# One transformer block with routed experts: batch 0 split by halves, later batches and the routing moved into the attention loop

## The chip, the cores and the metric

The kernel runs on one core of a Trainium2 chip. The metric is the device time of one execution in microseconds (us). The core has five engines that run beside each other and meet at semaphores: TensorE (PE, matmuls and transposes), VectorE (DVE), ScalarE (ACT), GpSimd (POOL) and SyncE (SP, here only a queue of DMAs). ACT and POOL issue DMAs too.

## The reference

Input x is 4 x 1024 x 128, in float32. It is normalised over the last axis (no weights), and the result xn goes two ways; both results are added to x.

```
xn = (x - mean) / sqrt(var + 1e-5)
q, k, v = xn @ Wq + bq, xn @ Wk + bk, xn @ Wv + bv        # 16 heads of 8
a = q k^T / sqrt(8) - slope[h] * (1023 - key)             # causal
attention = softmax(a) v @ Wo + bo
top 2 of 8 experts by xn @ Wr, weights = softmax of the two logits
ffn = sum over the two: weight * (silu(xn Wg[e]) * (xn Wu[e])) @ Wd[e] / sqrt(12)
out = x + attention + ffn
```

## The kernel before

**Batches first.** For each of the 4 batches x is normalised (DVE, with a Square pass on ACT), turned by PE (L1042), multiplied by Wr for the logits (L1049), by Wq and Wk in two halves of 512 columns (L1057) and by Wv (L1064). ACT evicts q and k twice (L659), once in float32 and once as bfloat16. DVE (split_queries, L802) and POOL (L546 to L550) then split each q and k into three bfloat16 parts. SP stores the parts in DRAM, 5 DMAs of 256 KB for q and 3 for k (L433), and load(g, hf) (L410) fetches them back with other rows together: a head of 8 columns becomes 72 rows of products of parts, and fixed rows add the ALiBi slope, the negated maximum and the causal edge.

**Routing.** After all batches DVE picks the two experts of each token (top, L848), PE counts them with two matmuls (L1071), and DVE works out the row of each token in a table of slots sorted by expert (L872 to L907). ACT fills that table with padding, 9 DMAs of 520 KB (L668). All this stands in DVE's order ahead of the first maxima.

**Attention loop.** A group g is 4 heads of one batch: 16 groups, in turns of 38 steps. Scores are computed twice. The max pass (chunk, L1076) gives the score blocks with queries in the partitions, in turn over four PSUM banks, and DVE takes the maximum of each (read_chunk, L910). The maxima are turned by PE, negated by ACT (L677), split in three by POOL (split_maxima, L559) and written by SP into a row of the stacks (place_maxima, L445), one call for each half of the queries. Then scores (L1098) gives the scores less their maximum, with keys in the partitions; ACT exponentiates them, POOL clears what lies above the diagonal (L599), and products (L1118) multiplies by v. In the turn of group g, PE alternates chunk(g + 1, i) and scores(g, i + 3), all in the order of the text. The pass of group 0 runs alone, before the loop. The second half's maxima of g are placed in the first steps of turn g and read at step 8 by scores(g, 11).

SP's text in turn g: place_maxima(g, 1), place_maxima(g + 1, 0), in turns 1 to 8 one expert's weights, 3 DMAs of 256 KB, then load(g + 2, 0) and load(g + 2, 1), each behind a wait for the scores that still read the buffer. POOL scatters 4 tiles of tokens a turn into the slots (scatter, L582): three copies, a wait, and an indirect DMA that first waits for the one before it.

**After the loop** come the output projection (L1191) and 71 tiles of slots through their experts in a hardware loop (L1246), an indirect DMA for each back to its tokens, and the final sums (L1023).

Of the kernel before, what the change touches and what calls it, by code (L numbers as in the profile page):

```python
# [8 lines left out]
u32 = mybir.dt.uint32  # L9
# [21 lines left out]
ROW_ZERO = ROW_ONE + PARTS  # L31
ROW_MAX = 99
# [3 lines left out]
ROWS_DIAG = ROWS + STEPS  # L36
E, TOPK, HID = 8, 2, 512
# [92 lines left out]

def turns_in_order():
# [6 lines left out]
    for g in range(G):  # L138
        ahead = g + 1 < G
        for i in range(FILLS):  # L140
            if ahead:
                turns.append(("chunk", g + 1, i))
            if i == LATE_MAXIMA:
                turns.append(("maxima", g, 1))
            if i == EARLY_MAXIMA and ahead:
                turns.append(("maxima", g + 1, 0))
# [17 lines left out]
def constants(nc):  # L164
# [28 lines left out]
def build(nc, x, Wq, bq, Wk, bk, Wv, bv, Wo, bo, Wr, Wg, Wu, Wd, out):  # L193
# [8 lines left out]
    with ctx:  # L202
# [6 lines left out]
        def sems(name, n=2):  # L209
# [5 lines left out]
        xn = sb("xn", [P, NT * C])  # L215
# [6 lines left out]
        xb = [weights[:, 0:T], weights[:, T:2 * T]]  # L222
        sq = weights[:, 2 * T:3 * T]
        xt = [weights[:, 3 * T:4 * T], weights[:, 4 * T:5 * T]]
        full = [weights[:, 5 * T:6 * T], weights[:, 6 * T:7 * T]]
# [5 lines left out]
                 for a in (weights[:, 9 * T:12 * T], prob_sb[:, 0:3 * T])]  # L231
        qs = [sb(f"qs{i}", [ROWS_DIAG, 2, HG, HALF], bf16) for i in range(2)]
        ks = [sb(f"ks{i}", [ROWS_DIAG, 2, HG, HALF], bf16) for i in range(2)]
# [13 lines left out]
        stat = sb("stat", [P, 5, BT])  # L247
# [10 lines left out]
        negated = [rt_all[0:HG * QT, i * P:(i + 1) * P] for i in range(2)]  # L258
        mrest = [rt_all[0:HG * QT, (2 + i) * P:(3 + i) * P] for i in range(2)]
        raw = rt_all[:, 4 * P:4 * P + 2 * HG * QT * (HD + 1)].rearrange("p (f m w) -> p f m w", f=2, w=HD + 1)  # L260
# [10 lines left out]
        stage = [sb(f"stage{i}", [P, ROW]) for i in range(2)]  # L271
        stage_idx = [sb(f"stage_idx{i}", [P, 1], u32) for i in range(2)]
# [4 lines left out]
        row_t = [sb(f"row_t{i}", [P, P]) for i in range(2)]  # L277
# [13 lines left out]

# [983 lines left out]
```

## Time and profile before

| | us |
|---|---|
| median of 3 runs (lowest, highest) | 773.91 (773.11, 775.2) |
| the profiled execution | 776.42 |
| its span, first to last instruction | 774.6 |
| busy in the span: PE, DVE, ACT, POOL | 702.5, 591.3, 436.6, 327.7 |

The profile is of one execution. A row of a timeline gives the start, the time to the end of the last instruction merged into it, the engine, the line and the operands; what stands in brackets is the idle time before and what ended it. SPq, ACTq and POOLq are DMA instructions as issued. PE counts as busy while a matmul is in its pipeline, so a full PE need not be at its peak. The granted clock is the share of TensorE's full rate of 2.4 GHz; its two levels are 1.0 and 0.5 (1.2 GHz).

### The profile page before, as it was taken

To read this page: it belongs to the slowest core of one execution; us is meant where nothing else is said; L and a number is where in the kernel's file an instruction comes from. 1 tells how busy PE (TensorE), PEld (TensorE's weight loads), DVE (VectorE), ACT (ScalarE), POOL (GpSimd) and SP (SyncE) were. 2 spreads that over 40 slices of the span, in tenths; PEclk is the share of its full clock that TensorE was granted. 3 is DMA by queue.
4 is the path that set the end of the run, shared out by engine and by line. 5 is a ranking of instruction groups with operands and counts; after the bars stand their busy time and mean duration, and the time that the engine had idled before them with its cause. 6 is when DMAs were issued, how large, how long until landed. Compare 5 with 4: busy or idle time off the path is not lost.

```text
span 774.6 us, 17771 instructions
## 1 busy us (share of the span) xinstructions
PE 702.5 (91%) x5610; PEld 434.4 (56%) x5611; DVE 591.3 (76%) x1773; ACT 436.6 (56%) x892; POOL 327.7 (42%) x625
## 2 busy tenths in 40 slices
PE   2973599999999999999999999998899999999980
PEld 2552134444444444444444443543699999999980
DVE  5697999888888988988988898882456666666645
ACT  3542037877777776777777777678543333333330
POOL 2354025543653563464456356447123333333330
PEclk9976559999999999999999999999999999999995
DMA  7779932145224324413211211203122222222218
GB/s 158 167 197 273 195 60 58 41 104 114 66 67 108 85 51 105 108 34 102 74 48 44 69 53 41 65 16 121 18 46 50 51 51 45 50 49 50 51 34 325
DMA packets 114493, 66.74 MB, mean 86 GB/s; under 512 B 65804, under 2 KB 102924, under 8 KB 114428
## 3 DMA queue, kind: packets, MB, share of 16 engines
q1 hardware_dynamic: 99596, 50.12, 27.7%
q10 hardware_dynamic: 10512, 6.89, 4.2%
q0 software_dynamic: 4320, 8.92, 3.5%
q8 instruction: 34, 0.56, 0.3%
q14 instruction: 31, 0.25, 0.1%
HBM read 41.30 MB, written 24.19 MB: 85 GB/s over the span
## 4 chain that ended last, share of the span: by engine, by line
PE 74%; DVE 9%; DMA 6%; issue 3%; ACT 3%; POOL 3%; SPq 1%; POOLq 0%; ACTq 0%; DVEq 0%
PE ps L1230 16%; PE ps L1084 15%; PE ps L1131 15%; PE ps L1113 14%; PE ps L1240 8%; PE ps L1142 2%; DMA ks<-alibi_parts 2%; DMA vall<-routed 2%; DMA qs<-mt 1%; DVE mx L926 1%; POOL prob_sb L599 1%; DVE junk L921 1%; ACT prob_sb L700 1%; PE ps L1049 1%; PE ps L1212 1%
## 5 line engine op out<-in xcount | busy, mean ns | idle before, releaser
L700 ACT ACTIVATE prob_sb<-ps 128x512 f32<-128x512 f32 (+1 forms) x608 | 307.4, 577 | 106.8 <-PE ps L1113 81.4
L921 DVE CUSTOM_DVE_ANT_0 junk<-ps,causal_sb 128x256 bf16<-128x256 f32 (+3 forms) x512 | 218.5, 486 | 40.2 <-PE ps L1084 37.4
L1084 PE MATMUL ps<-ks,qs 99*128 99x512 bf16 (+3 forms) x768 | 233.2, 341 | 9.9 <-DVE mx L921 7.6
L1113 PE MATMUL ps<-qs,ks 127*128 127x128 bf16 (+4 forms) x1152 | 226.0, 275 | 3.7 <-DMA qs<-mt 2.2
L926 DVE TENSOR_REDUCE mx<-ps 128x1 f32<-128x512 f32 x256 | 157.2, 681 | 7.0 <-PE ps L1084 5.7
L599 POOL TENSOR_SCALAR_AFFINE_SELECT prob_sb<-prob_sb 128x512 f32<-128x512 f32 x128 | 79.5, 633 | 188.6 <-ACT prob_sb L700 188.6
L1131 PE MATMUL ps<-prob_sb,vs 128*32 128x512 f32 (+3 forms) x1536 | 156.8, 496 | 0.6 <-POOL prob_sb L599 0.3
L1084 PEld LDWEIGHTS ps<-ks,qs 99*128 99x128 bf16 x768 | 70.8, 99 | 125.9 <-DVE mx L921 37.5
L1113 PEld LDWEIGHTS ps<-qs,ks 102*128 102x128 bf16 (+1 forms) x1152 | 101.6, 98 | 69.7 <-ACT prob_sb L700 10.5
L1230 PE MATMUL ps<-row_t,prob_sb 128*128 128x128 f32 x1136 | 138.4, 275 | 1.1 <-DVE row_t L974 1.1
L1230 PEld LDWEIGHTS ps<-row_t,prob_sb 128*128 128x128 f32 x1136 | 132.5, 192 | 1.3 <-issue 1.3
L618 POOL DMA_INDIRECT routed<-y_out,y_idx x71 | 68.0, 958 | 141.6 <-DVE y_idx L1018 119.6
L1007 DVE TENSOR_TENSOR prob_sb<-ps,prob_sb 128x512 f32<-128x512 f32 x71 | 49.1, 692 | 67.3 <-ACT prob_sb L735 49.8
L1240 PE MATMUL ps<-weights,prob_sb 128*128 x568 | 75.2, 275 | 0.2 <-DVE prob_sb L1007 0.2
L741 ACT ACTIVATE y_out<-ps,row_meta 128x128 f32<-128x128 f32 x71 | 26.1, 367 | 86.5 <-PE ps L1240 86.5
L590 POOL DMA_INDIRECT slots<-stage,stage_idx x64 | 63.8, 997 | 17.8 <-POOL stage_idx L588 17.8
L1240 PEld LDWEIGHTS ps<-weights,prob_sb 128*128 128x128 f32 x568 | 69.1, 192 | 0.6 <-issue 0.6
L1131 PEld LDWEIGHTS ps<-prob_sb,vs 128*32 128x32 f32 x1536 | 33.6, 108 | 53.9 <-issue 30.1
L735 ACT ACTIVATE prob_sb<-ps 128x512 f32<-128x512 f32 x71 | 42.3, 597 | 34.4 <-PE ps L1230 34.3
L965 DVE COPY prob_sb<-weights 128x1024 f32 x71 | 49.3, 694 | 13.6 <-issue 9.4
L1142 PEld LDWEIGHTS ps<-ident,ot 128*128 128x128 f32 x128 | 14.7, 141 | 15.8 <-issue 13.4
L586 POOL COPY stage<-xn 128x128 f32<-128x128 f32 x64 | 20.2, 315 | 3.6 <-DMA slots<-stage,stage_idx 3.4
(133 smaller groups left out, 499.1 us busy)
## 6 DMA issues: line engine op xcount, KB each, us to landing
qs<-q_split SPq DMA_DIRECT2D x96, 96.0 KB
ks<-k_split SPq DMA_DIRECT2D x96, 96.0 KB
slots<-padrow ACTq DMA_DIRECT2D x9, 520.0 KB, 10.7
row_x<-slots SPq DMA_DIRECT2D x144, 32.0 KB
q_split<-weights SPq DMA_DIRECT2D x10, 256.0 KB, 4.8
q_split<-prob_sb SPq DMA_DIRECT2D x10, 256.0 KB, 4.0
weights<-in_L_attn_x SPq DMA_DIRECT2D x4, 512.0 KB, 5.0
weights<-in_L_ffn_Wg SPq DMA_DIRECT2D x8, 256.0 KB, 2.9
```

What stands on the lines that cost most here:

```text
L590: pool.indirect_dma_start(slots[:, :], bass.IndirectOffsetOnAxis(ap=stage_idx[r][:, :], axis=0), stage[r][:, :], None).then_inc(s_scatter[ ...
L599: nc.gpsimd.affine_select(out=first, in_=first, compare_op=ALU.is_ge, fill=0.0, base=0, pattern=[[0, HG], [1, P]], channel_multiplier=-1). ...
L618: pool.indirect_dma_start(routed[:, :], bass.IndirectOffsetOnAxis(ap=y_idx[s % 4][:, :], axis=0), y_out[s % 2][:, :], None).then_inc(s_rou ...
L700: nc.scalar.activation(prob[u % PROBS][:, h:h + heads, 0:n], ps[:, score_bank(g, j), 0:heads * n].rearrange("p (c t) -> p c t", c=heads), ...
L921: ins = nc.vector.tensor_tensor_reduce(out=junk[bank][:, k * n:(k + 1) * n], in0=src, in1=causal_sb[:, HALF - n:HALF], scale=1.0, scalar=N ...
L926: ins = nc.vector.tensor_reduce(dst[:, at:at + 1], src, AX.X, ALU.max)
L965: nc.vector.tensor_copy(wgu[s % 2][:, :].rearrange("p (w x) -> p w x", w=2), both[:, :, bass.ds(e * HID, HID)]).then_inc(s_wgu, 1)
L1084: last = nc.tensor.matmul(ps[:, bank_of("chunk", g, i), k * n:(k + 1) * n], qs[g % 2][0:ROW_MAX, qt // QT, h + k, (qt % QT) * P:(qt % QT + ...
L1113: last = nc.tensor.matmul(ps[:, score_bank(g, j), k * n + lo - q0:k * n + hi - q0], ks[g % 2][0:rows, kt // QT, h + k, (kt % QT) * P:(kt % ...
L1131: last = nc.tensor.matmul(ps[32 * h:32 * h + 32, 6, q0:HALF], vs[g % 2][:, kt, h, :], prob[u % PROBS][:, h, 0:HALF - q0],  start=(kt == 0) ...
L1230: last = nc.tensor.matmul(ps[:, 2 * w + s % 2, j * P:(j + 1) * P], wgu[s % 2][:, at:at + P], row_t[s % 2][:, :], start=True, stop=True)
L1240: last = nc.tensor.matmul(ps[:, 6 + s % 2, 0:C], hid[s % 2][:, j * P:(j + 1) * P], wd_sb[:, bass.ds(e * HID + j * C, C)], start=(j == 0), ...
```

## The change

- **Batch 0 by halves.** x comes in halves; mean and variance come from bn_stats in 128-column pieces instead of a sum and a Square pass; q and k of batch 0 are projected, evicted, split (all by DVE) and stored in halves of 512 columns, and load(0, ...) follows each half. All of x has its own place, so no load of x waits for another. Constants are issued partly by ACT.
- **Later projections within the first max pass.** Batch 1 follows batch 0 before the pass. Batches 2 and 3 are cut into 9 pieces each, which PE runs behind the steps of LATE_PIECES of the pass of group 0. ACT evicts logits and values too; the bias of v is added where POOL copies v for a group.
- **Splits half a batch a group.** POOL splits batch 1 before the loop, and q or k of batch 2 or 3 in each of turns 0 to 3. SP stores batch 2 at the end of its text of turn 1, batch 3 at the end of that of turn 3.
- **Routing in the loop.** DVE's routing runs as single steps behind every fourth chunk of turns 0 to 4; the count matmuls take a PSUM turn in turn 2. SP issues the padding at the end of its text of turns 0 to 3 (3, 2, 2 and 2 DMAs). Expert weights move to the end of turns 5 to 12.
- **Free scatters.** Scatters run in turns 5 to 14, straight from xn, whose rows now have 130 columns with the token's weight and index; no copies, and no wait but one between the first and second choice.
- **Fixed rows are 32.** The rows of maxima follow those of ALiBi directly, so the fixed rows are one block of 32 with full rows in DRAM; the products use 75, 78 and 103 rows instead of 99, 102 and 127.

```diff
-ROW_ZERO = ROW_ONE + PARTS
-ROW_MAX = 99
+ROW_MAX = ROW_ONE + PARTS
...
+ROWS_FIXED = 32
...
+LATE_PIECES = (4, 5, 10, 11, 12, 13, 14, 16, 17, 19, 20, 22, 23, 24, 26, 27, 29, 30)
+COUNT_GROUP, COUNT_AT = 2, 4
+SCATTER_FROM = 5
+SCATTERS_AFTER = {3: 4, 8: 1, UNITS - 1: 1}
+MORE_SCATTERS_TO = SCATTER_FROM + 4
+PAD_GROUPS = 4
+LATER_SPLITS = {1: 2, 3: 3}
+WEIGHTS_FROM = 5
...
+            for f in range(2):
+                sp.dma_start(xb[0][:, f * HALF:(f + 1) * HALF].rearrange("p (j c) -> p j c", c=C),
+                             x[0, f * HALF:(f + 1) * HALF].rearrange("(j p) c -> p j c", p=P)).then_inc(s_x_first[f], 16)
+            sp.dma_start(ident[:, :], eye).then_inc(s_ident, 16)
+            for dst, src in ((wq_sb[:, :], Wq), (wk_sb[:, :], Wk),
+                             (bias_qk[:, 0:1], bq.rearrange("(c a) -> c a", a=1)),
+                             (bias_qk[:, 1:2], bk.rearrange("(c a) -> c a", a=1))):
+                sp.dma_start(dst, src).then_inc(s_wqk, 16)
...
+            def store_split(b, cols, done):
+                for s, dst in enumerate((q_split, k_split)):
+                    mine = dst[b * NHG:(b + 1) * NHG].rearrange("g h r t -> (g h) r t")
+                    for k in range(2 * PARTS - 1 if s == 0 else PARTS):
+                        sp.dma_start(mine[:, k * HD:(k + 1) * HD, cols],
+                                     split[b % 2][:, s, k % PARTS, cols]).then_inc(done, 16)
...
+            for hf in range(2):
+                for s in range(2):
+                    sp.wait_ge(s_part3[s], hf + 1)
+                store_split(0, slice(hf * HALF, (hf + 1) * HALF), s_split_first[hf])
+            for hf in range(2):
+                sp.wait_ge(s_split_first[hf], STORED)
+                load(0, hf)
+            for hf in range(2):
+                load(1, hf)
+            def store_later_split(b):
+                for s in range(2):
+                    sp.wait_ge(s_part3[s], 2 + b)
+                store_split(b, slice(0, T), s_split[b])
+            store_later_split(1)
...
-                if g == 0:
-                    sp.wait_ge(s_v_ps, B)
-                if 1 <= g <= E:
-                    expert_weights(g - 1)
                 if g + 2 < G:
+                    if (g + 2) % NHG == 0:
+                        sp.wait_ge(s_split[(g + 2) // NHG], STORED)
                     sp.wait_ge(s_score, exps_of(g, 7))
                     load(g + 2, 0)
                     sp.wait_ge(s_score, exps_of(g, UNITS - 1))
                     load(g + 2, 1)
+                if g in LATER_SPLITS:
+                    store_later_split(LATER_SPLITS[g])
+                if g == WEIGHTS_FROM:
+                    sp.wait_ge(s_v_ps, 2 * B)
+                    for b in range(2, B):
+                        sp.wait_ge(s_split[b], STORED)
+                if WEIGHTS_FROM <= g < WEIGHTS_FROM + E:
+                    expert_weights(g - WEIGHTS_FROM)
+                if g == 0:
+                    sp.wait_ge(s_pad, 2)
+                for i in range(g, PAD_LOADS, PAD_GROUPS):
+                    if g < PAD_GROUPS:
+                        sp.dma_start(slots[i * PAD * P:(i + 1) * PAD * P, :].rearrange("(j p) c -> p j c", p=P),
+                                     padrow[:, :, :]).then_inc(s_padded, 16)
...
+            def split_later(b, s):
+                parts = split[b % 2][:, s]
+                pool.wait_ge(s_qk, projected(b, s))
+                pool.wait_ge(s_part3[s], b + 1)
+                nc.gpsimd.tensor_tensor(rest[s], full[b % 2][s], parts[:, 0, :], ALU.subtract).then_inc(s_rest[s], 1)
+                pool.wait_ge(s_rest[s], 2 + b)
+                nc.gpsimd.tensor_copy(parts[:, 1, :], rest[s]).then_inc(s_part2[s], 1)
+                pool.wait_ge(s_part2[s], 2 + b)
+                nc.gpsimd.tensor_tensor(parts[:, 2, :], rest[s], parts[:, 1, :], ALU.subtract).then_inc(s_part3[s], 1)
...
+            split_later(1, 0)
+            pool.wait_ge(s_const, CONST)
+            pool.wait_ge(s_v, 2)
             copy_values(0)
+            split_later(1, 1)
             split_maxima(0, 0)
...
-            def scatter(n, r):
-                if n:
-                    pool.wait_ge(s_scatter[r], n * 16)
-                nc.gpsimd.tensor_copy(stage[r][:, 0:C], xn[:, n * C:(n + 1) * C]).then_inc(s_staged, 1)
-                nc.gpsimd.tensor_copy(stage[r][:, C:ROW], meta[:, n, r, 0:2]).then_inc(s_staged, 1)
-                nc.gpsimd.tensor_copy(stage_idx[r][:, :], meta[:, n, r, 2:3]).then_inc(s_staged, 1)
-                pool.wait_ge(s_staged, n * 6 + 3 * r + 3)
-                pool.indirect_dma_start(slots[:, :], bass.IndirectOffsetOnAxis(ap=stage_idx[r][:, :], axis=0),
-                                        stage[r][:, :], None).then_inc(s_scatter[r], 16)
+            def scatter(k):
+                r, n = divmod(k, NT)
+                if k == NT:
+                    pool.wait_ge(s_scatter[0], NT * 16)
+                    nc.gpsimd.tensor_copy(xn[:, :, C:ROW], meta[:, :, 1, 0:2]).then_inc(s_second, 1)
+                    pool.wait_ge(s_second, 1)
+                pool.indirect_dma_start(slots[:, :], bass.IndirectOffsetOnAxis(ap=slot_of[:, n, r:r + 1], axis=0),
+                                        xn[:, n, :], None).then_inc(s_scatter[r], 16)
...
+                        if g < 2 * (B - 2):
+                            split_later(2 + g // 2, g % 2)
+                        if g == SCATTER_FROM:
+                            pool.wait_ge(s_meta, 1)
+                            pool.wait_ge(s_padded, 16 * PAD_LOADS)
+                        scatter_after(g, u)
...
+            for par in range(2):
+                for stacks, fixed in ((qs, fixed_q), (ks, fixed_k)):
+                    act.dma_start(stacks[par][ROW_ONE:ROW_ONE + ROWS_FIXED, :, :, :].rearrange("r f h t -> r (f h t)")
+                                  .bitcast(u16), fixed).then_inc(s_fixed, 16)
...
+            deviations(0, 0, 1)
+            act.wait_ge(s_wqk, 4 * 16)
+            nc.scalar.mul(bias_q_scaled[:, :], bias_qk[:, 0:1], HD ** -0.5).then_inc(s_bias, 1)
+            copy_tokens(0)
+            act.wait_ge(s_bias, 1)
+            deviations(1, 1, 2)
+            for s in range(2):
+                take_first(0, s)
+            copy_logits(0)
+            for s in range(2):
+                take_first(1, s)
+            take_values(0)
+            copy_tokens(1)
+            copy_logits(1)
+            deviations(2, 2, B)
+            for s in range(2):
+                take_later(1, s)
+            take_values(1)
+            for b in range(2, B):
+                normalise(b)
+            nc.scalar.activation(warm[:, 1:2], warm[:, 0:1], ACT.Exp).then_inc(s_warm, 1)
...
+            for b in range(2, B):
+                copy_tokens(b)
+                copy_logits(b)
+                for s in range(2):
+                    take_later(b, s)
+                take_values(b)
+                if b == 2:
+                    negate_maxima(0, 0)
...
+            for b in range(2):
+                measure(b)
+                variances(b, b, b + 1)
+                scales(b, b, b + 1)
+                normalise(b)
+            for s in range(2):
+                split_first(0, s)
+            for b in range(2, B):
+                measure(b)
+            variances(2, 2, B)
+            for s in range(2):
+                split_first(1, s)
+            scales(2, 2, B)
+            later = slice(2 * BT, NT)
+            nc.vector.scalar_tensor_tensor(shift[:, later], mean[:, later], -1.0, r[:, later], ALU.mult, ALU.mult
+                                           ).then_inc(s_shift, 1)
...
+                    if i % 4 == 2:
+                        settled()
+                        next(choosing if g < COUNT_GROUP else placing, None)
+                    if (g, i) == (COUNT_GROUP, COUNT_AT):
+                        take_counts()
...
+            pe.wait_ge(s_ident, 16)
+            for i in range(2):
+                transpose_tokens(0, i)
+            pe.wait_ge(s_wqk, 4 * 16)
+            for i in range(2):
+                for s in range(2):
+                    project(0, s, i)
+            pe.wait_ge(s_const, CONST)
+            route(0)
+            for i in range(2):
+                value(0, i)
+            for i in range(2):
+                transpose_tokens(1, i)
+            route(1)
+            for s in range(2):
+                for i in range(2):
+                    project(1, s, i)
+            for i in range(2):
+                value(1, i)
...
+            pieces = later_pieces()
             for i in range(FILLS):
                 chunk(0, i)
+                if i in LATE_PIECES:
+                    next(pieces)
...
+                    if (g, i) == (COUNT_GROUP, COUNT_AT):
+                        count_choices()
```

## Rows read from the trace of the kernel before

**Rows 1.** Page, the span in 40 equal slices: granted TensorE clock in tenths.

```profile
PEclk9976559999999999999999999999999999999995
```

**Rows 2.** Timeline of SP's queue, 90 to 260: start us, us, engine, line, operation.

```profile
221.41 14.11 SPq L451 DMA_DIRECT2D qs<-mt  x6
...
245.53 0.74 SPq L422 DMA_DIRECT2D ks<-alibi_parts  x1
248.62 2.02 SPq L451 DMA_DIRECT2D qs<-mt  x3
```

**Rows 3.** Windows of the loop: window, us, busy us of each engine (instructions), clock, DMA.

```profile
220.00:260.00 40.00, 40.00 (x336) 18.26 (x334) 35.73 (x124) 31.19 (x68) 23.80 (x58) 1.00 0.24 65
```

**Rows 4.** Timeline, 60 to 122: routing, first max pass, first scores.

```profile
69.22 3.44 SPq L433 DMA_DIRECT2D q_split<-prob_sb  x5
...
74.27 0.42 DVE L860 SCALAR_TENSOR_TENSOR rt_all<-rt_all,logits 128x256 f32<-128x256 f32 x1
...
79.14 16.93 ACTq L668 DMA_DIRECT2D slots<-padrow  x9
...
86.77 0.67 DVE L921 CUSTOM_DVE_ANT_0 junk<-ps,causal_sb 128x512 bf16<-128x512 f32 x1
...
93.35 9.63 DVE L926 TENSOR_REDUCE mx<-ps 128x1 f32<-128x512 f32 x16
...
107.32 1.49 PE L1113 MATMUL ps<-qs,ks 127*128 127x128 bf16 x6
```

**Rows 5.** Timeline, 0 to 60: batch 0 from the first transposes to its split.

```profile
12.94 1.94 PE L1042 MATMUL ps<-ident,xn 128*128 128x128 f32 x8 [12.94 <-DVE xn L800]
...
14.13 0.58 ACT L646 COPY weights<-ps 128x512 f32<-128x512 f32 x1 [1.91 <-PE ps L1042]
...
15.56 3.58 PE L1049 MATMUL ps<-wr_sb,weights 128*128 128x8 f32 x16 [0.67 <-ACT weights L646]
...
18.99 3.76 PE L1057 MATMUL ps<-weights,wq_sb 128*128 128x512 f32 x4
...
24.94 1.23 DVE L808 TENSOR_TENSOR weights<-weights 128x1024 f32<-128x1024 f32 x1 [4.25 <-ACT weights L659]
...
27.23 2.91 POOL L546 TENSOR_TENSOR weights<-weights 128x1024 f32<-128x1024 f32 x1 [21.94 <-ACT weights L659]
```

**Rows 6.** Timeline of TensorE, 243 to 275: columns as in rows 2.

```profile
246.41 0.39 PE L1084 MATMUL ps<-ks,qs 99*128 99x512 bf16 x1
...
252.33 0.38 PE L1113 MATMUL ps<-qs,ks 102*128 102x512 bf16 x1
```

**Rows 7.** DMA view of the whole span: count, KB each, median us to landing.

```profile
weights<-in_L_ffn_Wd SPq DMA_DIRECT2D x8, 256.0 KB, 5.0
...
qs<-mt SPq DMA_DIRECT2D x96, 4.0 KB, 1.7
```

**Rows 8.** DMA view, 62 to 79 (stores of splits): GB/s in 40 slices.

```profile
GB/s 108 140 121 111 164 198 207 210 212 229 231 210 272 371 405 381 395 386 366 299 352 357 410 376 390 390 386 381 371 366 400 395 386 405 400 299 164 87 53 0
```

**Rows 9.** DMA view, 79 to 97 (fills of the slots): GB/s in 40 slices.

```profile
GB/s 0 0 127 296 284 273 298 237 170 233 244 183 223 194 220 216 186 209 171 218 251 170 207 224 272 251 207 188 251 264 207 155 187 216 192 205 172 173 240 253
```

**Rows 10.** DMA view, 97 to 108: busy tenths in 40 slices; issue, count, KB, landing.

```profile
DMA  9999999999999999998744100000000000000000
...
qs<-mt SPq DMA_DIRECT2D x3, 4.0 KB, 6.2
```

**Rows 11.** Windows of 2 us: columns as in rows 3.

```profile
66.00:68.00 2.00, 0.00 (x0) 0.00 (x0) 2.00 (x1) 1.21 (x1) 2.00 (x1) 1.00 1.09 279
68.00:70.00 2.00, 0.00 (x0) 0.00 (x0) 2.00 (x6) 0.00 (x0) 1.94 (x2) 0.51 1.02 386
...
112.00:114.00 2.00, 2.00 (x18) 0.81 (x17) 1.52 (x6) 1.48 (x3) 1.32 (x3) 0.89 0.02 4
```

**Rows 12.** Timeline, 537 to 566: the last turn's end.

```profile
542.24 1.57 ACT L700 ACTIVATE prob_sb<-ps 128x512 f32<-128x512 f32 x3 [0.68 <-PE ps L1113]
...
542.88 2.36 PE L1131 MATMUL ps<-prob_sb,vs 128*32 128x512 f32 x32 [0.27 <-POOL prob_sb L599]
```

More of the change, by code:

```diff
@@ L221, in build @@
         wd_sb = weights[:, 2 * E * HID:3 * E * HID]
[L222 to L225, printed above, removed]
+        xb = [weights[:, b * T:(b + 1) * T] for b in range(B)]
+        xt = [weights[:, 4 * T:5 * T], attn[:, 0:T]]
+        full = [[weights[:, at:at + T] for at in (5 * T, 6 * T)], xb[0:2]]
         rest = [weights[:, 7 * T:8 * T], weights[:, 8 * T:9 * T]]
@@ new lines, in _, with take_first @@
+            affine = ((bias_q_scaled[:, :], HD ** -0.5), (bias_qk[:, 1:2], 1.0))
+            def take_first(hf, s):
+                cols = slice(hf * HALF, (hf + 1) * HALF)
+                act.wait_ge(s_qk_ps, 2 * hf + s + 1)
+                for dst in (full[0][s][:, cols], split[0][:, s, 0, cols]):
+                    nc.scalar.activation(dst, ps[:, banks_of(0, 1 + s)[hf], :], ACT.Identity, bias=affine[s][0],
+                                         scale=affine[s][1]).then_inc(s_qk, 1)
@@ new lines, in take_later @@
+            def take_later(b, s):
+                act.wait_ge(s_qk_ps, 4 * b + 2 * s + 2)
+                if b >= 2:
+                    act.wait_ge(s_rest[s], b)
+                if b == 2:
+                    for hf in range(2):
+                        act.wait_ge(s_split_first[hf], STORED)
+                if b == 3:
+                    act.wait_ge(s_split[1], STORED)
+                for dst in (full[b % 2][s], split[b % 2][:, s, 0, :]):
+                    for i, bank in enumerate(banks_of(b, 1 + s)):
+                        last = nc.scalar.activation(dst[:, i * HALF:(i + 1) * HALF], ps[:, bank, :], ACT.Identity,
+                                                    bias=affine[s][0], scale=affine[s][1])
+                    last.then_inc(s_qk, 1)
@@ L947, in _ @@
             join_maxima(0)
+            choosing, placing = choose(), place()
             for g in range(G):
@@ new lines, in value @@
+            def value(b, i):
+                if i == 0 and b == 1:
+                    pe.wait_ge(s_v, 2)
+                if i == 0 and b >= 2:
+                    pe.wait_ge(s_qk, projected(b, 0))
+                for j in range(4):
+                    at = (4 * i + j) * P
+                    last = nc.tensor.matmul(ps[:, banks_of(b, 3)[i], j * P:(j + 1) * P], xt[b % 2][:, at:at + P],
+                                            wv_sb[:, :], start=True, stop=True)
+                last.then_inc(s_v_ps, 1)
```

523 lines of the change are left out of this document (282 added, 241 removed).

## The prediction

> **What bounds the kernel now.** I read the page's slices first, then the timeline of TensorE and of SP's queue through one turn of the attention loop, then the timeline up to the first scores, then the DMA view of the stretches with heavy traffic. TensorE's granted clock by slices shows the stages [rows 1]: some 105 us in which it falls to half twice, because PE waits, then the loop and the experts at full clock, then a tail. In the loop one turn lasts 27.2 us (place_maxima of two turns running start at 221.41 and 248.62 [rows 2]) and the chain of waits runs through PE's matmuls alone, so any wait that PE takes on in a turn lengthens the run by its whole length. PE is busy 40.0 of 40 us there and DVE 35.7, 24.3 a turn [rows 3]: second, close behind. The first stage is no bound of one engine: x is normalised, turned, projected, split and stored for four batches in a row, then DVE routes, and only then reads the first maxima (86.77); the first scores start at 107.3 [rows 4]. The diff shortens this stage and puts part of it into the first max pass and the loop. So I ask when the first scores come, and what the loop pays.
>
> **The first stage, step by step.** Mark: first scores, 107.3 before.
> (1) Normalising. The Square pass goes; 8 bn_stats and 8 scale-and-shift instructions of 128 columns come. The trace has neither; the nearest rows are 0.42 us for 256 columns [rows 4] and 1.23 for 1024 [rows 5], so 0.15 to 0.42 each; I take 0.2, nearer the long one's rate since they run back to back. ACT now issues 11 DMAs before its first square root. I put PE's first transposes at 11 (10 to 13) against 12.94.
> (2) To the first stored half. Transposes and copies take 2.6 as before (12.94 to 15.5): 13.6. Four projection pieces, each half of the 3.76 us row [rows 5], at half clock: until 21. ACT evicts each in two pieces of 0.58, DVE splits the halves of q and k in 3 instructions of half the 1.23 us row, 1.7 together: first half ready at 20.5. Second half: ACT takes the logits first, and PE routes (3.58 at half clock, half that at full) only after all four pieces, so ACT waits until 23 to 24, evicts until 25.5, and DVE, after measuring batches 2 and 3, ends at 29. SP stores 8 pieces (5 whole ones took 3.44 us [rows 4], so 8 take 5.5; half ones I put at 4.5): 33.5. The load of group 0, seven DMAs of 0.4 to 0.74 [rows 2], takes 3.2 and I let it land 4 later: first chunk at 41.
> (3) ACT meanwhile takes batch 0's values, then batch 1 (turn, route, q, k, values: 15 us with PE half the time at half clock), normalises batches 2 and 3 (16 pieces of 0.3, half of an 0.58 us copy, 4.6) and loads Exp: free at 45 (43 to 47).
> (4) The first pass is DVE's today: 16 full reads take 9.63 us [rows 4], its 48 reads some 22. The 18 new pieces wait on ACT in turn: per batch a copy of 1.2, a route of 2 to 3.6, two q pieces with a chunk each of 2.3 to 4.3, evictions of q and k 2.3 each, values. That is 12 us for batch 2, 2 for the next transposes, 10 for batch 3 until q is out, then 6 for the values and the last chunks: 30, so first scores at 45 + 30 = 75 to 76. All at full clock gives 70, all at half clock 82. SP's store of batch 1, POOL's split of it (three instructions of 2 to 3 us, as 2.91 in [rows 5], twice) and the padding are hidden here.
> Gain: 107.3 - 76 = 31 us, between 25 and 37. DVE's routing before the pass (70 to 87) is the largest part that goes.
>
> **The loop: SP's queue.** In before, SP ends load(g+2, 1) at 246.27 (245.53 + 0.74), 0.14 before PE's next turn starts (246.41), and is free until the next maxima, 248.62. These reach PE where the 512-column score with 102 rows starts, 252.33, 5.9 into the turn; the three DMAs take 2 us to issue and land 1.7 later, near 251.8: half a microsecond of slack [rows 2, 6, 7]. Behind load(g+2, 1) the change queues: 3, 2, 2, 2 fills of padding of 520 KB after turns 0 to 3, and the 8 stores of a split batch (2.1 MB) after turns 1 and 3. place_maxima of the next turn stands behind them on SP, and PE, in order, behind it.
> Two prices. By issue time alone: 5.5 us for 8 stores, 16.93/9 = 1.9 for a fill [rows 4], less for the first, which I put at 0.4; with 2.2 us free and 0.5 slack the waits are 1.4, 5, 0 and 5: 11 us. By landing: stores move at some 385 GB/s [rows 8], fills at 285 for the first 0.6 MB and 210 after [rows 9]; the load ahead I let drain 1 us into the turn. The bulk ends 7.9, 11.1 to 11.6, 5.3 and again 11.1 to 11.6 us into the turn. That the maxima wait for it is shown: the first ones, issued after 97 while the fills were still moving on ACT's queue, took 6.2 us to land where 1.7 is usual [rows 7, 10], and that traffic ends at 103, in the 23rd of 40 slices. With 1.5 for the landing the maxima come at 9.4, 12.7, 6.8 and 12.7, which is 3.5, 6.8, 0.9 and 6.8 too late: 18 us. All fills at 207 GB/s and the stores at 250 would make it 26. I take 18, because the 6.2 us row is the same transfer behind the same fills.
> The Trainium skill (DMA: Bandwidth & Descriptors, Queues, rings and completion order) says that a transfer's semaphore write lands only after every earlier write of that DMA engine, across its queues. By that rule the wait is the 18 us, and issuing the fills from ACT would not have helped; by issue alone it is 11.
> Clock. From 66 PE does nothing before the routing; the clock is full until 68 and half after it, and it came back near 112.4, after dense work from before 107 [rows 11]. Waits of 6.8 us are long enough to drop it. What follows runs at half speed for some 3 to 7 us and loses half of them: 2.5 each for the two long waits, none or little for the 3.5. I add 5 (0 to 9).
>
> **The loop: the rest.** DVE gets 13 or 14 choosing steps in turns 0 and 1 and some 25 placing ones in turns 2 to 4, one behind every fourth chunk: mostly 0.42 us [rows 4], at most 3.7 us a turn. 24.3 + 3.7 = 28.0 against 27.2 in turn 0, less in the others: +0.5 (0 to 5, if each step also costs a chunk its place). POOL: each scatter loses three copies and a wait and keeps its 1 us issue; 6 or 7 a turn in turns 5 to 14; the split of half a batch (6.5 us) in turns 0 to 3 replaces four scatters (7 us): nothing, since POOL is hidden; without that cover the selects in front of the last products would be late. Expert weights go from before load(g+2, 0) to behind load(g+2, 1) in turns 5 to 12: 768 KB then lie before the maxima; at the rates above they take 2 to 3.7 from 1 us into the turn and the maxima land by 4.5 to 6.2, against the 5.9 needed, while today the last of them lands in 5.0 [rows 7], in front of a load: 0 (-2 to +6). Fewer fixed rows: 75, 78 and 103 rows instead of 99, 102 and 127 leave a matmul's columns as they are; their loads become four of 256 KB off the path: 0. End: today PE's last 32 products start at 542.88, released by a select that POOL ran after its scatters; ACT's last exponentials run until 543.8 [rows 12], so only 0.5 goes (0 to 2). Output projection and experts do not change.
>
> **Sum.** -31 + 18 + 5 + 0.5 + 0 - 0.5 = -8 us. The profiled execution took 776.4 us for a span of 774.6; 776.4 - 8 = 768.4. The median of the runs shown is 773.9, 2.5 below the profiled one, so 766.
>
> **Rivals.** (a) The bulk hardly delays the maxima: 16 small pieces slip between large ones, the ring takes the fills in 0.4 us each, the clock stays up. Then the waits shrink to about 4 and the sum to -31 + 4 + 0.5 - 0.5 = -27: 747. For it: maxima issued right behind a load of 0.6 MB land in the usual 1.7. Against: 6.2 us behind the fills.
> (b) Slower: SP's queue keeps PE waiting in every turn that got work, weights included. Waits of 26, clock 9, eight turns with weights 1 us late each, 8: -31 + 26 + 9 + 8 + 0.5 - 0.5 = +12: 786. It decides as soon as these waits pass 31 us together. For it: half a microsecond of slack; against: 256 KB of weights landed in 5.0 [rows 7].
> (c) The first pass eats the gain: the pieces run at half clock throughout, each waits for ACT, and DVE sits behind them. First scores at 90 and the same waits in the loop: -17 + 18 + 5 = +6, about 780; with shorter waits it is no change. For it: the clock was at half through the whole first pass of before [rows 1]; against: PE had little to do in it.
> (d) The diff's moves do what they say; I see no part that falls out.
>
> **How the numbers follow.** Forecast 0.48, (a) 0.27, (b) 0.15, (c) 0.10. A measurement tells 0.3%, 2.3 us, from no change: faster is below 771.6, slower above 776.2. The forecast's own range is 755 to 775: 0.42 faster, 0.05 same, 0.01 slower; (a) is all faster; (b) slower; (c) 0.03 faster, 0.03 same, 0.04 slower. Faster 0.72, same 0.08, slower 0.20. For 8 in 10 the range goes from 744, which takes in (a), to 782, which leaves out most of (b).
>
> **What would show it.** First scores near 76 and first chunk near 41: steps 1 to 4. PE idle before a 512-column score, ended by the DMA of mt, some 6 us into turns 1 to 4, longest in 2 and 4, with mt landings far over 1.7 us: the SP step; slices of half clock behind them: the clock step; turns of 27.2 there instead: rival (a). Such waits in turns 6 to 13 as well: (b). DVE idle in the first pass while PE waits for ACT, first scores after 85: (c). The prediction is wrong if the first scores come outside 70 to 82 or the waits sum to less than 11 or more than 26.

## The result and the profile after

Changed kernel: 793.66 us (median of four, 787.61 to 800.96); before, on the same chip, 773.72 (773.11 to 775.20). Ratio 1.0226, 95% interval 1.0185 to 1.0267: slower by about 2%, where 766 and faster had been forecast. Medians are of all runs; a ratio takes only the runs within 1.5% of a kernel's fastest, which are three of four here and in e9, four of ten in e3, and one of four in e4. The profiled execution took 794.28 for a span of 792.5, 17.9 more than before's 774.6. The spread is part of the result: the changed kernel varies by 13 us in four runs, before by 2 in four (by 9 in 23 on another chip).

**The first stage** did nearly what was forecast. The timeline of TensorE, from the first transposes to the first chunk and the first scores (start, us, engine, line, operation, [idle before <- what ended it]):

```profile
12.87 1.94 PE L1232 MATMUL ps<-ident,xn_all 128*128 128x128 f32 x8 [12.87 <-DVE xn_all L947]
...
45.45 2.19 PE L1315 MATMUL ps<-ks,qs 75*128 75x512 bf16 x5 [9.73 <-DMA ks<-alibi_parts]
...
78.92 0.83 PE L1344 MATMUL ps<-qs,ks 103*128 103x128 bf16 x6
```

First scores at 78.92 against 107.32 [rows 4]: 28.4 us gained.

**The loop** gives it back. Slices of the page (compare [rows 1]), then one window per turn, turns 0 to 5 (window, us, busy us of PE, PEld, DVE, ACT, POOL with their instructions, clock, DMA share, GB/s):

```profile
PE   3779989879959999999999999999899999999980
...
PEclk9959996959976999999999999999999999999995
```

```profile
78.92:110.36 31.44, 29.91 (x223) 12.19 (x221) 29.43 (x107) 21.32 (x44) 13.98 (x20) 0.95 0.13 35
110.36:148.35 37.99, 33.63 (x230) 14.03 (x226) 27.05 (x94) 21.34 (x45) 14.00 (x20) 0.82 0.34 76
148.35:191.70 43.35, 34.74 (x232) 14.39 (x228) 27.71 (x95) 21.60 (x46) 13.96 (x20) 0.76 0.37 102
191.70:221.60 29.90, 27.71 (x230) 12.24 (x227) 26.59 (x93) 20.66 (x45) 14.23 (x20) 1.00 0.34 78
221.60:264.05 42.45, 33.90 (x230) 14.06 (x227) 27.06 (x89) 21.34 (x45) 8.49 (x17) 0.76 0.38 103
264.05:291.33 27.28, 27.28 (x230) 12.47 (x226) 24.34 (x83) 20.62 (x45) 15.39 (x24) 1.00 0.22 64
```

A turn of before has 27.2 us, all of it PE busy at clock 1.00 [rows 2, 3]. So each row splits in two: window less PE busy is what PE waited, PE busy less 27.2 is what its own work took longer. (A window's edge can move a few matmuls to a neighbour, so single turns are good to some 0.5 us.) Turns 1 to 4 waited 4.36 + 8.61 + 2.19 + 8.55 = 23.7 and worked 6.4 + 7.5 + 0.5 + 6.7 = 21.1 longer. From turn 5 on the turns are as before. The window of turn 0 starts at the first scores; between the same two points before takes 29.4 (107.32 to 136.73), so turn 0 is 2 us longer.

The waits are those that were forecast, at the same score and by the same releaser (timeline of TensorE):

```profile
120.80 0.61 PE L1344 MATMUL ps<-qs,ks 78*128 78x512 bf16 x1 [4.36 <-DMA qs<-mt]
...
163.26 0.61 PE L1344 MATMUL ps<-qs,ks 78*128 78x512 bf16 x1 [8.61 <-DMA qs<-mt]
...
199.54 0.39 PE L1344 MATMUL ps<-qs,ks 78*128 78x512 bf16 x1 [1.76 <-DMA qs<-mt]
...
236.23 0.61 PE L1344 MATMUL ps<-qs,ks 78*128 78x512 bf16 x1 [8.55 <-DMA qs<-mt]
```

SP's queue at the start of turn 2 shows why; in before, place_maxima stood right behind the load [rows 2]:

```profile
147.47 0.74 SPq L452 DMA_DIRECT2D ks<-alibi_parts  x1
148.33 3.14 SPq L437 DMA_DIRECT2D q_split<-weights  x5
151.51 3.21 SPq L437 DMA_DIRECT2D k_split<-weights  x3
154.76 1.35 SPq L514 DMA_DIRECT2D slots<-padrow  x2
156.16 22.32 SPq L479 DMA_DIRECT2D qs<-mt  x6
```

The longer work is the clock. Windows of 2 us behind the wait of turn 1:

```profile
118.00:120.00 2.00, 0.00 (x0) 0.00 (x0) 0.00 (x0) 0.00 (x0) 1.94 (x2) 1.00 0.25 50
120.00:122.00 2.00, 1.20 (x4) 0.66 (x5) 0.13 (x1) 0.50 (x1) 1.92 (x2) 0.63 0.00 0
122.00:124.00 2.00, 2.00 (x14) 1.37 (x16) 1.07 (x7) 0.98 (x3) 0.93 (x1) 0.50 0.00 0
...
132.00:134.00 2.00, 2.00 (x11) 0.33 (x9) 1.80 (x6) 1.14 (x3) 0.46 (x2) 0.50 0.00 0
134.00:136.00 2.00, 2.00 (x12) 0.73 (x9) 1.22 (x3) 0.93 (x2) 1.05 (x3) 0.96 0.02 4
```

The granted clock is still 1.00 while PE waits, falls to 0.50 (the lower of its two levels) as PE starts again, and stays there for 13 us in which PE is busy without a gap; the same score takes 0.61 us instead of 0.39. Behind the longer waits of turns 2 and 4 it fell some 5 and 6 us before PE started again, and PE then worked 15 and 14 us at half clock. In each of the three turns the work took longer by about half of its time at half clock: 6.4, 7.5 and 6.7 us for 13.4, 15.3 and 14.0.

### The profile page after: what moved, and what is told of

It is laid out like the page before. It is cut to its first block, busy times and chain, and to the rows that moved or that the text cites. A ratio compares the mean times of both kernels' runs of the same rounds, so it can differ in the third digit from the quotient of the medians.

```text
span 792.5 us, 17756 instructions
## 1 busy us (share of the span) xinstructions
PE 710.7 (90%) x5610; PEld 435.1 (55%) x5611; DVE 570.1 (72%) x1781; ACT 447.9 (57%) x932; POOL 303.5 (38%) x441
## 4 chain that ended last, share of the span: by engine, by line
PE 69%; DMA 8%; SPq 7%; DVE 5%; POOL 4%; issue 4%; ACT 3%; POOLq 0%; ACTq 0%; DVEq 0%
PE ps L1476 16%; PE ps L1315 14%; PE ps L1344 12%; PE ps L1362 12%; PE ps L1486 8%; DMA qs<-mt 5%; PE ps L1373 2%; POOL prob_sb L654 2%; SPq L437 2%; SPq L479 2%; ACT prob_sb L819 2%; DMA weights<-in_L_attn_x 2%; DMA vall<-routed 1%; PE ps L1255 1%; DVE mx L1104 1%
## 5 line engine op out<-in xcount | busy, mean ns | idle before, releaser
L1344 PE MATMUL ps<-qs,ks 103*128 103x128 bf16 (+4 forms) x1152 | 233.5, 281 | 27.9 <-DMA qs<-mt 26.1
L1315 PE MATMUL ps<-ks,qs 75*128 75x512 bf16 (+3 forms) x768 | 234.8, 344 | 10.8 <-DMA ks<-alibi_parts 9.7
L1344 PEld LDWEIGHTS ps<-qs,ks 78*128 78x128 bf16 (+1 forms) x1152 | 102.3, 99 | 97.2 <-DMA qs<-mt 30.1
L1315 PEld LDWEIGHTS ps<-ks,qs 75*128 75x128 bf16 x768 | 73.3, 102 | 129.6 <-issue 42.3
L1476 PE MATMUL ps<-row_out_all,prob_sb 128*128 128x128 f32 x1136 | 138.4, 275 | 1.1 <-DVE row_out_all L1161 1.1
L1476 PEld LDWEIGHTS ps<-row_out_all,prob_sb 128*128 128x128 f32 x1136 | 132.5, 192 | 1.3 <-issue 1.3
L681 POOL DMA_INDIRECT routed<-row_out_all,y_idx x71 | 68.2, 961 | 141.2 <-DVE y_idx L1206 116.1
L862 ACT ACTIVATE row_out_all<-ps,row_meta 128x128 f32<-128x128 f32 x71 | 26.1, 368 | 86.5 <-PE ps L1486 86.5
L634 POOL DMA_INDIRECT slots<-xn_all,slot_of x64 | 62.7, 979 | 15.2 <-issue 14.9
L610 POOL CAST mt<-row_x 16x128 bf16<-16x128 f32 x32 | 9.6, 299 | 82.5 <-ACT row_x L786 82.3
```

The lines of the kernel that those rows point to most:

```text
L634: pool.indirect_dma_start(slots[:, :], bass.IndirectOffsetOnAxis(ap=slot_of[:, n, r:r + 1], axis=0), xn[:, n, :], None).then_inc(s_scatter ...
L681: pool.indirect_dma_start(routed[:, :], bass.IndirectOffsetOnAxis(ap=y_idx[s % 4][:, :], axis=0), y_out[s % 2][:, :], None).then_inc(s_rou ...
L1315: last = nc.tensor.matmul(ps[:, bank_of("chunk", g, i), k * n:(k + 1) * n], qs[g % 2][0:ROW_MAX, qt // QT, h + k, (qt % QT) * P:(qt % QT + ...
L1344: last = nc.tensor.matmul(ps[:, score_bank(g, j), k * n + lo - q0:k * n + hi - q0], ks[g % 2][0:rows, kt // QT, h + k, (kt % QT) * P:(kt % ...
L1476: last = nc.tensor.matmul(ps[:, 2 * w + s % 2, j * P:(j + 1) * P], wgu[s % 2][:, at:at + P], row_t[s % 2][:, :], start=True, stop=True)
```

## The experiments

The kernel before takes 776.73 us on the chip of e1 to e4, 778.68 on that of e5 to e7 and after_again, and 777.48 on that of e5_again, e8 and e9; each ratio is to the one on the same chip. The theory: the 45 us in turns 1 to 4 (46 by the edges that the expectation took) are waits behind the bulk (the padding and the split stores) and the clock that falls behind them. The rivals: the routing steps, POOL's splitting or the bytes themselves.

**e1_bulk_mid: all the bulk to behind place_maxima(g, 1).** There SP has nothing to do until the next group's first maxima, some 10 us later.

```diff
                 place_maxima(g, 1)
+                if g in STORES_MID:             # {2: 2, 4: 3}
+                    store_later_split(STORES_MID[g])
+                for i in FILLS_MID.get(g, ()):  # {0: (0, 1, 2), 1: (3, 4, 5), 3: (6, 7, 8)}
+                    ...
                 if g + 1 < G:
                     place_maxima(g + 1, 0)
...
-                if g in LATER_SPLITS:
-                    store_later_split(LATER_SPLITS[g])
...
```

> All fills and both stores move on SP's queue from behind load(g+2, 1) to behind place_maxima(g, 1): fills by threes in turns 0, 1 and 3, the stores of batch 2 in turn 2 and of batch 3 in turn 4. Theory: the 46 us by which turns 1 to 4 are too long are PE's waits for the maxima (23) and the half clock behind three of them (some 21). Then these turns come down to 27.2 to 27.7, PE's waits for mt fall below 4 us over the loop, the clock stays at 1.00 from the first scores on, and the time is 749 (746 to 753). Rival 1, the turns are long because of what else they got (routing steps on DVE, half a batch of splitting on POOL, the same bytes moving beside PE): only the 23 us of waits go, the clock still falls, 771 or more. Rival 2, the bulk now delays the maxima of the next group or the loads behind it: the waits only move, about 785.

757.56 us, ratio to before 0.975 (0.9708 to 0.9791). Turns 1 to 4 by windows, and what PE waited for from 60 to 270 (us in total, times, longest):

```profile
109.49:139.73 30.24, 29.00 (x230) 12.49 (x226) 27.86 (x94) 20.80 (x45) 14.01 (x20) 0.94 0.48 95
139.73:170.20 30.47, 29.37 (x232) 12.68 (x229) 28.41 (x95) 20.98 (x46) 13.71 (x20) 0.94 0.38 110
170.20:199.51 29.31, 27.86 (x230) 12.23 (x227) 26.94 (x93) 20.64 (x45) 14.62 (x20) 1.00 0.48 98
199.51:227.92 28.41, 27.53 (x230) 12.40 (x226) 26.31 (x89) 20.63 (x45) 8.37 (x17) 1.00 0.39 116
```

```profile
PE ps L1327 <- DVE mx L1105: 3.5, 5, 1.2
...
PE ps L1345 <- DMA qs<-mt: 0.8, 1, 0.8
```

The same bytes, steps and splits, and 36 us of the time are gone: the place on SP's queue is the cause. But the turns stop at 28.4 to 30.5: with the bulk out of the way DVE (26 to 28 us busy a turn) is next, and PE waits for its reads ahead of the early maxima (L1327 is their transpose). The theory had missed this.

**e2_fills_mid and e3_dose: half of the move each.** e2 moves the fills as e1 and leaves the stores; e3 moves the stores and leaves 1, 2, 3 and 3 fills behind load(g+2, 1).

> Only the fills move, as in e1; the eight stores stay behind load(g+2, 1) of turns 1 and 3. Theory: turns 1 and 3 come down to 27.2 to 27.7 (-10.8 and -2.7); in turns 2 and 4 the maxima are issued some 1.5 us earlier and land faster, so waits of about 6 us instead of 8.4, but the clock falls as before and some 14 us of work run at half speed: about 776 (772 to 780). Rival, a wait costs its own length and little more: 749 + 12 = 761.

> The stores move as in e1; the fills stay behind load(g+2, 1) in doses of 1, 2, 3 and 3 after turns 0, 1, 2 and 3. Theory, a wait of 4.4 us drops the clock and one of 2.6 does not: turn 1 waits 0 to 1 us, turn 2 2.6 and both at full clock, turns 3 and 4 wait 4.4 each and run some 13 us at half clock, 11 us longer each: 749 + 0.5 + 2.6 + 22 = 774 (768 to 778). Rival, the loss by the clock is in proportion to the wait (the 2.5 us for 6.8 us that the prediction took): 749 + 12 + 4 = 765, and a shorter stretch at half clock in turn 2 as well.

e2: 778.47 (ratio 1.0027, 1.0001 to 1.0053), as expected, but made up otherwise: turns 2 and 4 waited only 3.78 and 3.24 and worked 9.7 and 8.2 longer. e3: 787.2 (774.05 to 801.32 in ten runs), ratio 1.0062 (1.0018 to 1.0107). In the profiled one of 774.05, waits of 2.39, 5.21 and 5.86 cost 2.2, 6.8 and 2.7 of clock: the clock also falls behind 2.39, against the theory, and its price follows the wait in no order.

**e4_issue_only: SP's issue time without the bytes.** As e1, with eight narrow stores (64 columns) left behind the load and the rest mid-turn.

```diff
-                    store_later_split(LATER_SPLITS[g])
+                    ...
+                    store_split(LATER_SPLITS[g], slice(0, NARROW), s_split[LATER_SPLITS[g]])
...
```

> As e1, but eight narrow stores (64 of the 1024 columns, 16 KB each) stay behind load(g+2, 1) of turns 1 and 3, and the other 960 columns go mid-turn: SP's issue time without the bytes. Theory, the waits come from issue and from the landing behind the bytes, about half each: 8 issues of 0.4 to 0.63 us take 3.2 to 5.0, of which 2.7 are free, so waits of 0.5 to 2.3 in turns 2 and 4 and a clock that stays up: 750 to 754. Rival, it is the issue alone that counts: waits of 4 us or more and the clock falls in both, about 770.

772.03 (759.29 to 775.86, four runs): the waits were as expected, the time was not. TensorE's timeline and windows in turn 2 of its profile (775.86):

```profile
145.07 0.39 PE L1350 MATMUL ps<-qs,ks 78*128 78x512 bf16 x1 [2.17 <-DMA qs<-mt]
```

```profile
144.00:146.00 2.00, 0.93 (x7) 0.71 (x8) 0.29 (x1) 0.45 (x1) 2.00 (x2) 1.00 0.37 91
146.00:148.00 2.00, 2.00 (x17) 0.76 (x14) 1.72 (x13) 1.41 (x4) 1.85 (x3) 0.56 1.00 330
...
164.00:166.00 2.00, 2.00 (x12) 1.42 (x9) 0.35 (x1) 0.28 (x1) 0.00 (x0) 0.50 0.72 194
166.00:168.00 2.00, 2.00 (x14) 0.89 (x15) 1.84 (x4) 1.69 (x4) 0.00 (x0) 0.82 0.21 49
```

A wait of 2.17 us is followed by 20 us at half clock; the turn takes 39.4 us, 10 us of it the clock's. Turn 4, after a wait of 2.00, is the same (39.0). So a short wait can cost as much as one of 8.6. It need not: three of the four runs, the profiled one among them, lie at 771 to 776, one at 759.

**e7_maxima_on_pool: past SP's queue.** The three DMAs of place_maxima go to POOL's queue, behind POOL's own split; the bulk stays.

```diff
-                place_maxima(g, 1)              # on sp
+                        place_maxima(g, 1)      # on pool, behind split_maxima(g, 1)
```

> The changed kernel, but the maxima are placed by POOL's queue right after POOL has split them, so SP's issue of the bulk no longer stands in front of them. If a transfer's completion lands only behind the writes that are queued before it on the same DMA engines, whatever queue they came from, PE still waits in turns 2 and 4 until some 11 us into the turn, 4 to 6 us each, the clock falls, and the time is 785 (778 to 794). If it is SP's issue alone that counts, the waits go but for POOL's own issue of about 1 us a transfer: 760 (756 to 766).

797.94 (ratio 1.0212, 1.0154 to 1.0269); neither number came. POOL's and TensorE's timeline in turns 1 and 2:

```profile
109.60 1.48 POOL L612 DMA_DIRECT2D qs<-mt  x3
...
118.42 0.61 PE L1341 MATMUL ps<-qs,ks 78*128 78x512 bf16 x1 [5.45 <-DMA qs<-mt]
...
155.70 1.48 POOL L612 DMA_DIRECT2D qs<-mt  x3
...
160.86 0.39 PE L1341 MATMUL ps<-qs,ks 78*128 78x512 bf16 x1 [1.79 <-DMA qs<-mt]
```

The first three by the DMA view, 108 to 119 (count, KB each, median us to landing):

```profile
qs<-mt POOLq DMA_DIRECT2D x3, 4.0 KB, 7.6
```

Issued under 4 us into the turn and on another queue, the maxima still landed late: 7.6 us (median of three) behind the three fills of turn 1, 4.0 behind the two of turn 3, 3.1 and 3.2 behind as many stores as SP had issued by then, against 1.7 [rows 7]. Traffic ahead on one queue holds up a transfer on another. By the Trainium skill (DMA: Bandwidth & Descriptors, Queues, rings and completion order) a semaphore write lands only after the earlier writes of its DMA engine, across queues; these rows agree. Whether it is that order or the time of the shared engines, no run here separates. The waits for the maxima fell from 23 to 9.6 us in sum, and the time did not: turns 1 to 3 worked 12.7, 10.1 and 9.7 longer, at clocks of 0.67, 0.74 and 0.74. The move also has a price of its own, which the expectation left out. POOL's selects come later behind its DMA issues, and PE now waits for one in nearly every turn, which the changed kernel's profile does not show (us in total, times, longest; from 78 to 570):

```profile
PE ps L1359 <- POOL prob_sb L649: 12.2, 15, 1.4
PE ps L1341 <- DMA qs<-mt: 9.6, 4, 5.5
```

So e7 shows the landing, not what the landing alone costs.

**after_again: the changed kernel once more.**

> The changed kernel once more, on the same chip as e5 to e7: 793 (787 to 801), waits of 4 to 9 us in turns 1, 2 and 4 and a clock at half for 14 to 21 us behind each; if the clock's loss is chance, these stretches differ from the first profile by several us while the waits stay.

798.82 (794.41 to 801.72). The windows of turns 1 to 4, with waits of 5.62, 8.87, 2.18 and 9.18:

```profile
104.47:149.86 45.39, 39.77 (x231) 15.52 (x227) 27.71 (x94) 22.08 (x45) 14.00 (x20) 0.70 0.32 64
149.86:188.71 38.85, 29.98 (x233) 13.37 (x230) 26.88 (x94) 20.92 (x46) 13.98 (x20) 0.87 0.45 115
188.71:224.76 36.05, 33.87 (x230) 13.94 (x226) 28.16 (x94) 21.31 (x45) 14.17 (x20) 0.81 0.29 63
224.76:263.95 39.19, 29.95 (x230) 13.22 (x226) 26.32 (x89) 20.74 (x45) 8.46 (x17) 0.87 0.43 112
```

Nearly the same waits, and the clock's price turn by turn is 12.6, 2.8, 6.7 and 2.8 instead of 6.4, 7.5, 0.5 and 6.7. In turn 7 the clock fell too, behind a wait of 2.08 for maxima that stood behind expert weights (the turn took 35.9 us). Windows of 2 us in turns 1 and 2 show how the longer wait came to cost less:

```profile
116.00:118.00 2.00, 1.84 (x7) 1.25 (x8) 0.77 (x4) 0.94 (x2) 1.03 (x1) 0.50 0.00 0
...
142.00:144.00 2.00, 2.00 (x16) 0.97 (x12) 1.02 (x3) 0.79 (x3) 0.11 (x1) 0.88 0.00 0
...
160.00:162.00 2.00, 0.00 (x0) 0.00 (x0) 0.00 (x0) 0.00 (x0) 1.92 (x2) 0.50 1.26 186
...
168.00:170.00 2.00, 2.00 (x12) 0.58 (x12) 1.05 (x10) 0.60 (x1) 0.00 (x0) 0.55 0.00 0
```

In turn 1 PE worked 26 us at half clock, from 116.2 to 142.5. In turn 2 the clock was already down while PE waited (until 165.02) and was back near 169.8, so only 4.8 us of work ran at half. The price is about half of that work in both, 12.6 and 2.8; why the clock stayed down so much longer in turn 1 is not shown.

**e9_eight_waits: the clock's price measured by itself.** On the fast kernel e5 (below), the same weights in twelve pieces instead of three, behind load(g+2, 1) of turns 5 to 12.

```diff
-                sp.dma_start(wg_sb[:, at:at + HID], Wg[e]).then_inc(s_weights, 16)
+                for j in range(HC):
+                    cols = slice(at + j * C, at + (j + 1) * C)
+                    sp.dma_start(wg_sb[:, cols], Wg[e][:, j * C:(j + 1) * C]).then_inc(s_weights, 16)
...
```

> As e5, but each expert's weights go in twelve pieces of 64 KB instead of three of 256 KB, behind load(g+2, 1) of turns 5 to 12: the same bytes with nine issues of about 0.4 us more, so PE should wait about 2 us in each of eight turns that had next to none. If a short wait is enough to take the clock down for long, as with 2.0 and 2.2 us in e4 (some 10 us lost each), then at the mean of the eight waits of 1.7 to 2.7 us so far (0 to 10.2, 6.3 in the mean) these turns lose 8 x (2 + 6.3) = 66 us: 816 (790 to 830). If the clock costs a third of the wait, as the prediction had it (2.5 for 6.8): 749 + 8 x 2.7 = 771.

821.58 (814.22 to 837.94), ratio 1.0563 (1.0523 to 1.0603), against 750.87 for the same kernel without the waits (e5_again, same chip). Windows of turns 6 to 9, the first four of the eight:

```profile
245.12:283.16 38.04, 34.60 (x230) 14.21 (x226) 26.67 (x89) 21.45 (x45) 8.43 (x17) 0.78 0.20 54
283.16:316.48 33.32, 29.28 (x231) 12.89 (x227) 25.69 (x86) 20.88 (x45) 8.97 (x17) 0.95 0.23 62
316.48:354.99 38.51, 34.44 (x230) 14.17 (x226) 25.23 (x83) 21.44 (x45) 16.37 (x25) 0.78 0.24 66
354.99:384.88 29.89, 27.37 (x230) 12.40 (x226) 24.49 (x83) 20.53 (x45) 16.25 (x25) 1.00 0.30 84
```

The eight waits were 3.44, 3.95, 4.07, 2.52, 4.00, 3.85, 4.29 and 3.81: 29.9 us, nearly twice the 2 each that were expected. The eight turns took 283.87, 66.3 over 8 x 27.2, so the work took 36.4 longer, 4.5 a turn instead of 6.3: the sum came as expected, from parts that were each off. In four turns the clock's price was 7 to 7.5, in three near 2, and in turn 9, behind 2.52, the clock stayed up. Nothing but the pieces differs from e5 in these turns: a wait alone does it, and its price is near 2, near 7 or nothing, not in proportion.

**e5_mid_spread and e6_late_spread: the routing steps.** Five a turn behind chunks 19 to 27 in turns 0 to 7, instead of eight in turns 0 to 4; scatters from turn 8. e5 is e1 with that, e6 the changed kernel with that.

```diff
-COUNT_GROUP, COUNT_AT = 2, 4
+COUNT_GROUP, COUNT_AT = 3, 4
+STEPS_AT = (19, 21, 23, 25, 27)
...
-                    if i % 4 == 2:
+                    if i in STEPS_AT:
```

> As e1 (bulk behind place_maxima(g, 1)), and the routing steps on DVE go from eight a turn behind every fourth chunk (turns 0 to 4) to five a turn behind chunks 19 to 27, after the early maxima (turns 0 to 7); the scatters follow in turns 8 to 15. In e1 turns 1 to 4 took 30.2, 30.5, 29.3 and 29.7, 10.9 over 27.2, with PE waiting for DVE's reads before the early maxima (1.24, 1.10, 0.63) and the clock at half for 3.5 and 4 us behind the first two. Theory: these 10.9 are DVE's, whose 24.3 us a turn and some 4.4 of steps pass 27.2; spread out they go: turns of 27.2 to 28 and 748 (745 to 752). Rival, POOL's splits or the stores beside PE lengthen these turns: they stay near 29.5, 756.

> The changed kernel with the routing steps spread as in e5 and the bulk left behind load(g+2, 1). Theory: in turns 1, 2 and 4 of the changed kernel DVE catches up while PE waits and runs at half clock, so the steps cost next to nothing there and spreading them gains 0 to 4: 790 (785 to 796). Rival, the steps cost the same 2.5 us a turn with the bulk in place: 783.

e5: 749.56, ratio 0.9609 (0.9575 to 0.9643), and again 750.87. Its turns 1 to 3:

```profile
108.15:135.39 27.24, 27.24 (x230) 12.42 (x226) 25.51 (x87) 20.53 (x45) 13.78 (x20) 1.00 0.51 106
135.39:163.60 28.21, 27.84 (x233) 12.67 (x230) 25.64 (x92) 21.01 (x46) 13.68 (x20) 1.00 0.42 121
163.60:191.59 27.99, 27.29 (x226) 12.23 (x224) 25.74 (x91) 20.25 (x45) 13.77 (x20) 1.00 0.47 101
```

DVE's 27 to 28 us a turn are down to 25.5 to 25.7, PE's waits for its reads are gone (by the edges used here e1's turns 1 to 4 are together 9.6 over 4 x 27.2, not 10.9), and so are 8 us of the time, 7.5 of them in turns 1 to 4, where neither kernel scatters yet. e6: 799.7 (794.73 to 803.07) beside the changed kernel's 798.82 on the same chip: with the bulk in place spreading the steps gains nothing. That DVE catches up while PE waits and runs slowly is the reading; in the profile after, PE waits for nothing but the maxima in turns 1, 2 and 4.

**e8_weights_mid and e5_again.** e8 is e5 with the weights of turns 5 to 12 behind place_maxima(g, 1) as well.

> As e5, and the expert weights of turns 5 to 12 also move from behind load(g+2, 1) to behind place_maxima(g, 1). In e5 PE still waits for the maxima for some 6 us over ten turns, the longest 1.5, and turns 6 to 13 take 27.4 to 29.0 against 27.2 before. Theory: half of that is the weights standing before the maxima: 3 to 6 us less than e5, 745 against 749.6. Rival, the weights land in time as the prediction had it and the turns are long for another reason (scatters): no change against e5.

> e5 once more on the same chip as e8 and e9: 749.6 (745 to 754); it is what e8 is held against.

745.45 (ratio 0.9574, 0.9546 to 0.9601) against 750.87 (0.9656, 0.9632 to 0.9679) for e5_again on the same chip: about 5 us, as expected. PE waits 2.7 us for maxima in the whole loop, 4.6 in e5_again, so the two profiles show 2 of the 5. This is the fastest version, 4.3% under the kernel before, with the first stage of the change unaltered.

## Why the prediction was wrong, step by step

**First stage, steps 1 to 4: right, each a little late.** Transposes 12.87 for 11 (10 to 13): DVE waited 2.07 us for ACT's square root, which stood behind 11 DMAs; that ate what the shorter normalising gave. First chunk 45.45 for 41. First scores 78.92 for 76, inside 70 to 82; gain 28.4 for 31. Rival (c), 90, did not come.

**SP's queue: right in place and cause, a third too small.** 4.36, 8.61, 1.76 and 8.55 = 23.3 us for 3.5, 6.8, 0.9 and 6.8 = 18, inside 11 to 26. By landing was the right choice: e7 shows the landing, e4 that eight issues alone make 2. Missing was that both add up: the maxima of turn 2 were issued from 156.16, 8 us behind the load's end, and PE went on 7.1 later, where 3.7 is usual (2 to issue, 1.7 to land [rows 2, 7]); a transfer took 3.9 us to land.

**Clock: the step that failed.** "What follows runs at half speed for some 3 to 7 us and loses half of them", two long waits, 5 us together (0 to 9). About half of the work at half clock is what was lost, as forecast; how long it lasts, and behind how many waits, was wrong. Measured: 13 to 15 us of work at half clock behind three waits, 21 us lost in this execution; 26, 5, 14 and 5 us behind four waits, one of them of 2.2, and 25 us lost in the second. Short stretches exist (in turn 3 of e6 the clock was back after 3.4 us of work), but the prediction took them for the rule. The row that I leaned on [rows 11] shows when the clock came back in the first stage, but not how long dense work had run by then; I read a short recovery into it. It also has the clock at half from 68 on, under 3 us behind PE's last matmul, so it gave no ground for "none or little" behind the wait of 3.5: turn 1 waited 4.36 and lost 6.4. The slices of before [rows 1] bore a hint: behind the stop at 66 the clock lies at or near half for most of three slices of 19 us, though PE stood still for part of them. None of the signs of being wrong that I named came true, since none of them was about the clock. With 21 in place of 5, 23.3 in place of 18 and the 2 us of turn 0 in place of 0.5 the sum is -28.4 + 23.3 + 21 + 2 - 0.5 = +17.4, measured +17.9: the rest of the sum was sound.

**DVE's steps: 0.5 came near by luck.** Turn 0, which no wait covers, took 2 us longer, 1.5 of them waits of PE, mostly for DVE. In turns 1 to 4 the steps cost nothing beside the other waits (e6); once these go they cost 8 us or more (e1 to e5), above my bound of 5. **Weights: 0 held in the first profile, as far as it shows,** with a stop in turn 7 of the second and 5 us in e8. POOL, fixed rows and the end were not tried by themselves.

**The rivals.** (b) named the right outcome and decides "as soon as these waits pass 31 us together": waits and clock made 44 to 45. Its weights were not the reason, and its clock of 9 was too small as well. (a), 747, is what one gets when the bulk does not delay the maxima (e1, e5), which needs another place on the queue. In chances, slower had 0.20.

## What to carry to other kernels

A queue that carries small urgent transfers is no place for bulk ahead of them, even where the issue time seems to fit: put the bulk behind the urgent transfer and in front of the next idle stretch, and look for delays across queues too. In a loop that TensorE bounds, price a wait at its own length plus what the clock takes afterwards, and take that price from several measured waits in the same loop, since it scatters. When a wait is removed, ask which engine was catching up under it.

## What the runs showed of the hardware

Behind most stops of PE of 1.7 to 9.6 us the granted clock fell to half; behind stops of 1.76 (the changed kernel, turn 3) and 2.52 us (e9, turn 9) it did not. It came back after 3 to 26 us of work, also where PE was busy without a gap. The price of a stop was about half of the work done at half clock; it ran from nothing to 12.7 us with no relation to the stop's length (1.79 us in e7: 10.1; 8.87 us in the second execution: 2.8), and differed between two executions of one kernel at the same place. Run times spread with it: 13 us in four runs of the changed kernel, 27 in ten of e3, 9 in 23 of before. What decides how long the clock stays down is open. The Trainium skill (TensorE: Matmul & The Clock Gate, HAM oscillation — how this bites in real kernels) has a loop whose DMA waits take the clock down each time; worked out from its figures, an estimate, 26.7 us over 32 waits are 0.8 lost a wait. The fall agrees with most of these rows; the loss here is mostly several times that.
